# An order of first transfers, the rows of A-down turned later, and 16 products of zeros at the start of PE

### What is the reference?

```python
# layer 0: x (64, 32, 512)
x = x + (x @ base_weight.T + base_bias + (x @ A0[ids].T) @ B0[ids].T)
# layer 1: F = 1376, padded to 11 blocks of 128
gate = x @ W_gate.T + 0.5 * (x @ A_gate[ids1].T) @ B_gate[ids1].T
up   = x @ W_up.T   + 0.5 * (x @ A_up[ids1].T)   @ B_up[ids1].T
act  = silu(gate) * up
x = x + act @ W_down.T + 0.5 * (act @ A_down[ids1].T) @ B_down[ids1].T
```

### Which lines change?

- SP sends x0 behind the row numbers, then the second half of the first weight slice, the second slice, x2 and the constants; ACT sends the first half of the first weight slice, and x1 behind its table load.
- POOL gathers B0's rows ahead of those of A-gate and A-up; its last gather waits for gate_in[0] instead of gate_in[1], and no piece of SP waits for that last gather any more.
- The 11 transposes of A-down's rows go from the first layer into the second: four behind gu 0, four behind the rank products, three behind gu_weights(2, 1). Their splits on ACT and DVE go with them.
- PE begins with 16 products of zeros (128x128 by 128x256) into a bank that is overwritten later; DVE writes the zeros first of all.

```diff
...
 FOLDED = J - 2
+WARM = 16
...
         zeros = sb("zeros", [P, 1])
-        tick = sb("tick", [P, 6])
+        tick = sb("tick", [P, 5])
         ident = sb("ident", [P, P], F32R)
...
         aguT_bank = gu_bank[1:3]
-        adT_bank = gu_bank
+        adT_bank = [gu_bank[2], gu_bank[2], rank_bank]
         last_rank_bank = gu_bank[J % GURING]
...
-        gathered = sem("gathered")
+        gathered, warm_ready = sem("gathered"), sem("warm_ready")
         zeroed, row_ready, ident_ready = sem("zeroed"), sem("row_ready"), sem("ident_ready")
...
+            def load_x(i):
+                sp.dma_start(x_raw[:, slice(*X_CUTS[i])], t[f"x{i}"]).then_inc(x_in[i], 16)
             sp.dma_start(rows_sb[:], t["rows"]).then_inc(rows_in, 16)
-            sp.dma_start(w0_raw[:, 0, HALVES[0]], t["w0_first"][0]).then_inc(w0_first_in[0], 16)
+            load_x(0)
             sp.dma_start(w0_raw[:, 0, HALVES[1]], t["w0_first"][1]).then_inc(w0_first_in[1], 16)
             load_w0(1)
+            load_x(2)
+            sp.dma_start(const_sb[:], t["const"]).then_inc(const_in, 16)
             sp.wait_ge(gathered, 1)
...
             for n, (j, s, arrived) in enumerate(pieces):
-                if n in (0, 2, 4, 7):
-                    sp.wait_ge(gathered, {0: 2, 2: 4, 4: 5, 7: 6}[n])
+                if n in (0, 2, 4):
+                    sp.wait_ge(gathered, {0: 3, 2: 4, 4: 5}[n])
                 sp.dma_start(ffn_raw[:, j, s], t["ffn"][j, s]).then_inc(arrived, 16)
...
             issued(0)
+            gather(b0_raw[:], b0_in, t["b0"], ids0)
+            issued(1)
             gather(a_raw[:, 0:2 * H], agu_in, t["a_gu"], ids1)
-            issued(1)
-            gather(b0_raw[:], b0_in, t["b0"], ids0)
             issued(2)
...
             issued(4)
-            pool.wait_ge(gate_in[1], 16)
+            pool.wait_ge(gate_in[0], 16)
             gather(b_raw[:, cut:], b_in[1], t["b_rest"], ids1)
-            issued(5)
...
         def _(act):
-            for i, cut in enumerate(X_CUTS):
-                act.dma_start(x_raw[:, slice(*cut)], t[f"x{i}"]).then_inc(x_in[i], 16)
-            act.dma_start(const_sb[:], t["const"]).then_inc(const_in, 16)
+            act.dma_start(w0_raw[:, 0, HALVES[0]], t["w0_first"][0]).then_inc(w0_first_in[0], 16)
             act.wait_ge(zeroed, 1)
             nc.scalar.activation(silu_sb[0][:, 0:1], zeros[:], ACT.Silu)
+            act.dma_start(x_raw[:, slice(*X_CUTS[1])], t["x1"]).then_inc(x_in[1], 16)
...
                 nc.scalar.copy(w0_tile(0)[0][:, own], w0_raw[:, 0, own]).then_inc(w0_hi_ready, 1)
-                x_split(half)
+                if half == 0:
+                    x_split(0)
             w0_split(1)
+            x_split(1)
             x_split(2)
...
             w0_split(3)
+            t_split(1)
             act.wait_ge(b0_in, 16)
             nc.scalar.copy(bw_hi[:], b0_raw[:]).then_inc(bw_hi_ready, 1)
-            t_split(1)
             agu_split(0)
...
             wgu_split(0, 0)
-            ad_split(0)
             wgu_split(0, 1)
...
-            ad_split(1)
-            ad_split(2)
             wgu_split(1, 0)
             wgu_split(1, 1)
-            ad_split(3)
-            ad_split(4)
-            bgu_split(0)
+            ad_split(0)
             wgu_split(2, 0)
+            wgu_split(2, 1)
             act.wait_ge(rankgu_done, 1)
...
             nc.scalar.copy(ranklo_sb[:], parts[:, :, 1]).then_inc(ranklo_ready, 1)
-            wgu_split(2, 1)
-            bgu_split(1)
+            ad_split(1)
+            ad_split(2)
+            bgu_split(0)
             for s in range(2):
...
                 nc.scalar.copy(tgu_hi[:, s], tgu_raw[:, s]).then_inc(tgu_hi_ready, 1)
+            bgu_split(1)
             bgu_split(2)
+            ad_split(3)
+            ad_split(4)
             wd_split(0)
...
+            nc.vector.memset(f32(tgu_lo[:, 0]), 0.0).then_inc(warm_ready, 1)
             nc.vector.memset(zeros[:], 0.0).then_inc(zeroed, 1)
...
                 rest(lo[:, own], w0_raw[:, 0, own], hi[:, own]).then_inc(w0_lo_ready, 1)
-                x_rest(half)
+                if half == 0:
+                    x_rest(0)
             w0_rest(1)
+            x_rest(1)
             x_rest(2)
...
             w0_rest(3)
-            dve.wait_ge(bw_hi_ready, 1)
-            rest(bw_lo[:], b0_raw[:], bw_hi[:]).then_inc(bw_lo_ready, 1)
             dve.wait_ge(rank0_done, 1)
...
             t_rest(1)
+            dve.wait_ge(bw_hi_ready, 1)
+            rest(bw_lo[:], b0_raw[:], bw_hi[:]).then_inc(bw_lo_ready, 1)
             agu_rest(0)
...
             wgu_rest(0, 0)
-            ad_rest(0)
             wgu_rest(0, 1)
...
-            ad_rest(1)
-            ad_rest(2)
             wgu_rest(1, 0)
             wgu_rest(1, 1)
-            ad_rest(3)
-            ad_rest(4)
-            bgu_rest(0)
+            ad_rest(0)
             wgu_rest(2, 0)
+            wgu_rest(2, 1)
             dve.wait_ge(ranklo_ready, 1)
...
             nc.vector.tensor_tensor(ranksum_sb[:], parts[:, :, 0], ranklo_sb[:], ALU.add).then_inc(ranksum_ready, 1)
+            ad_rest(1)
+            ad_rest(2)
             dve.wait_ge(ranksum_ready, 1)
...
                 last.then_inc(tgu_raw_ready, 1)
-            wgu_rest(2, 1)
+            bgu_rest(0)
             for s in range(2):
...
             bgu_rest(2)
+            ad_rest(3)
+            ad_rest(4)
             wgu_rest(3, 0)
...
+            def spin(count):
+                for _ in range(count):
+                    mm(gu_bank[1][:, 0:TOK], tgu_lo[:, 0, 0:P], tgu_lo[:, 0], start=True, stop=True)
+            pe.wait_ge(warm_ready, 1)
+            spin(WARM)
             w0_tiles(0, range(0, 2))
...
             w0_rows(KT - 1, 1)
-            pe.wait_ge(ad_in, 16)
-            ad_transposes(0, 4)
-            pe.wait_ge(agu_lo_ready, 1)
-            ad_transposes(4, 8)
             pe.wait_ge(bw_lo_ready, 1)
...
             b_rows(3, l0_done)
-            pe.wait_ge(agu_lo_ready, 2)
-            ad_transposes(8, J)
-            pe.wait_ge(ad_lo_ready, 1)
...
             last.then_inc(wgu_used, 2)
-            pe.wait_ge(ad_lo_ready, 3)
+            pe.wait_ge(agu_lo_ready, 2)
+            pe.wait_ge(ad_in, 16)
+            ad_transposes(0, 4)
             gu_weights(1, 0)
...
             last.then_inc(rankgu_done, 1)
+            pe.wait_ge(ad_lo_ready, 1)
+            ad_transposes(4, 8)
             gu_weights(1, 1)
-            pe.wait_ge(ad_lo_ready, 5)
+            pe.wait_ge(ad_lo_ready, 3)
             gu_weights(2, 0)
             gu_weights(2, 1)
+            pe.wait_ge(ranksum_ready, 1)
+            ad_transposes(8, J)
             pe.wait_ge(tgu_lo_ready, 2)
```

### What does the profiler show before the change?

How to read it: one execution, slowest core, us unless ns; L and a number is a source line. 1 busy time by engine, 2 the same in 40 slices (tenths; PEclk the granted TensorE clock), 3 DMA queues, 4 the chain that set the end, 5 groups by cost and what they waited for, 6 DMA issues and landing times.

```text
span 88.7 us, 1974 instructions; the slowest of 8 cores (87.9 to 88.7 us)
## 1 busy us (share of the span) xinstructions
PE 77.5 (87%) x619; PEld 76.3 (86%) x619; DVE 51.8 (58%) x109; ACT 44.6 (50%) x101; POOL 6.7 (8%) x16
## 2 busy tenths in 40 slices
PE   0007999959999999799999999999999999999970
PEld 0006899959999999699999999999999999999960
DVE  2022555476995395899999919868292421625330
ACT  0633624387890575768977728274470503433140
POOL 0098600000400000000000000000000000000000
DMA  0779999999529789999999920000000000000014
GB/s 1 159 203 285 218 336 288 296 303 369 211 74 337 201 269 302 362 305 315 296 349 343 368 107 4 0 0 7 0 4 0 0 0 0 0 7 0 0 68 168
DMA packets 7513, 14.54 MB, mean 164 GB/s; under 512 B 976, under 2 KB 2000, under 8 KB 7376
## 3 DMA queue, kind: packets, MB, share of 16 engines
q1 hardware_dynamic: 6192, 10.36, 36.7%
q0 software_dynamic: 736, 3.47, 12.5%
q10 hardware_dynamic: 576, 0.59, 2.9%
HBM read 13.90 MB, written 0.52 MB: 163 GB/s over the span
## 4 chain that ended last, share of the span: by engine, by line
PE 56%; DMA 28%; POOL 5%; issue 4%; POOLq 1%; DVE 1%; ACT 1%; SPq 0%; DVEq 0%; ACTq 0%
PE gu_bank L547 34%; DMA ffn_raw<-ffn_dram 25%; PE out_bank L547 20%; POOL a_raw L217 3%; DMA rows_sb<-rows_dram 3%; PE rank_bank L547 2%; POOLq L51 1%; POOL b_raw L217 1%; ACT wgu_hi L258 1%; POOL tick L221 1%; DVE x_raw L541 1%; DVE h_raw L417 0%; ACT silu_sb L285 0%; SPq L206 0%; DVE rows_sb L433 0%
## 5 line engine op out<-in xcount | busy, mean ns | idle before, releaser
L547 PE MATMUL gu_bank<-x_parts,wgu_hi 128*128 128x256 f32 x176 | 25.3, 284 | 0.5 <-DVE h_raw L417 0.5
L547 PEld LDWEIGHTS gu_bank<-x_parts,wgu_hi 128*128 128x128 f32 x176 | 23.0, 192 | 0.7 <-issue 0.7
L547 PE MATMUL out_bank<-h_parts,wd_hi 128*128 128x256 f32 x88 | 16.4, 283 | 0.0
L384 DVE TENSOR_TENSOR wgu_lo<-ffn_raw,wgu_hi 128x512 fp32r<-128x512 f32 x22 | 15.1, 689 | 2.0 <-ACT wgu_hi L258 1.3
L547 PE MATMUL gu_bank<-x_parts,wgu_lo 128*128 128x256 f32 x88 | 15.2, 284 | 0.0
L258 ACT CAST wgu_hi<-ffn_raw 128x512 fp32r<-128x512 f32 x22 | 13.6, 622 | 1.2 <-DMA ffn_raw<-ffn_dram 1.1
L547 PEld LDWEIGHTS out_bank<-h_parts,wd_hi 128*128 128x128 f32 x88 | 13.7, 192 | 0.0
L547 PEld LDWEIGHTS gu_bank<-x_parts,wgu_lo 128*128 128x128 f32 x88 | 12.6, 192 | 0.0
L547 PE MATMUL out_bank<-h_parts,wd_lo 128*128 128x256 f32 x44 | 12.5, 283 | 0.0
L417 DVE TENSOR_TENSOR h_raw<-gu_bank,silu_sb 128x256 f32<-128x256 f32 x11 | 4.6, 422 | 11.6 <-ACT silu_sb L285 11.6
L285 ACT ACTIVATE silu_sb<-gu_bank 128x256 f32<-128x256 f32 x11 | 4.2, 381 | 13.7 <-PE gu_bank L547 13.7
(11 more groups left out here) (105 smaller groups left out, 117.4 us busy)
## 6 DMA issues: line engine op xcount, KB each, us to landing
ffn_raw<-ffn_dram SPq DMA_DIRECT2D x33, 256.0 KB, 10.5
w_raw<-w_dram SPq DMA_DIRECT2D x3, 256.0 KB, 7.1
x_raw<-x_dram ACTq DMA_DIRECT2D x2, 128.0 KB, 3.4
w_raw<-w_first_dram SPq DMA_DIRECT2D x2, 128.0 KB, 5.0
x_raw<-x_dram ACTq DMA_DIRECT2D x1, 256.0 KB, 6.2
out_dram<-x_raw SPq DMA_DIRECT2D x1, 256.0 KB, 2.3
out_dram<-x_raw SPq DMA_DIRECT2D x2, 128.0 KB, 1.8
mask_sb<-mask_dram SPq DMA_DIRECT2D x1, 128.0 KB, 8.3
```

The costliest lines, as they stand in the source:

```text
L384: return nc.vector.tensor_tensor(lo, raw, f32(hi), ALU.subtract)
L547: return nc.tensor.matmul(out, w, v, start=start, stop=stop, skip_group_check=True)
```

### How long did it take before?

| | before |
|---|---|
| time, median of 3 runs | 91.17 us (91.11 to 91.39) |
| the profiled execution: its own time, its span | 90.28 us, 88.7 us |
| PE busy | 77.5 us (87%) |
| DVE, ACT, POOL busy | 51.8, 44.6, 6.7 us |
| PE waits: for the first x_hi; for the second half of the first weight slice | 6.5 us; 0.5 us |
| PE waits: for the gathered rows of A-down; for h_raw | 0.9 us; 0.5 us |
| PE busy from 40 to 84 us | 44.0 us of 44.0 |
| share of the 16 DMA engines in 20 to 25, 25 to 30, 30 to 35 us | 0.70, 0.78, 0.91 |
| granted TensorE clock, all stretches | 1.00 |

### What happened to the run time?

The edit cost 3.3% of the run time.

| | before | changed |
|---|---|---|
| first chip, median of 4 runs each | 91.28 us (91.11 to 91.66) | 97.23 us (94.92 to 99.23) |
| ratio there, 95% interval | | 1.0328 (1.0204 to 1.0452) |
| the profiled execution: its own time, its span | 90.28 us, 88.7 us | 95.25 us, 93.7 us |
| spans of the eight cores in it | 87.9 to 88.7 us | 90.8 to 93.7 us |
| mean granted clock of the cores | 0.998 to 1.00 | 0.963 to 1.00 |

The kernel became slower by about 3%. Two of the four changed runs took 99.2 us, with mean clocks of 0.82 to 0.90 on two to four cores of one die for a reason that no run here shows; the ratio compares undisturbed runs alone, which are the one at 94.92 us and a further one at 93.75 us that the median doesn't hold.

The account below looks back on a forecast made before the run. PE never stops from 36.5 us, so that block's start, set by PE's first-layer work and the second layer's weight pieces, bounds the time. Gain 1.8 - 0.8 + 0.5 = 1.5 us; forecast 89.6 us, range 88.4 to 90.7.

Parts of the forecast that it names:

- The first layer frees time on PE: First layer on PE: A-down's transposes leave (0.93 us idle, about 0.84 us work), products run at 0.12 us; some 3 us freed.
- The second layer's first product at 21.3 instead of 23.1: Start of the second layer on PE, after the first layer's rank products and DVE's queue of splits: 1.8 us earlier.
- The transposes come back inside the second layer, 0.8 us more: Second layer on PE: the eleven transposes of A-down add 0.8 us over what stood there before.
- The 0.5 us wait for h_raw goes: Second layer on PE: the wait for h_raw disappears, a gain of 0.5 us.
- That last piece would not bind any more: Second layer's weight transfers: pieces fill the 20 to 30 us hole (about 2.6 us), the last landing near 31.5, not 34.1.
- The rival to which I gave 0.11: Second layer: late third up piece holds ACT and tgu, PE idles about a microsecond, late A rows; 91.9 us, slower 0.11.

Follow-up runs that it names:

- a run of 94.31 us: The changed kernel as it is, run again beside the kernel before at 90.88 us; 94.81 us (94.31 to 99.22, 4 runs), ratio 1.0439.

### Why was the prediction wrong?

I forecast 89.6 us and a gain. The change costs 3 to 4%, and **the main cause is that the transposes of A-down's rows, with their splits on ACT and DVE, were moved into the second layer**. With that one part of the change alone the kernel took 93.26 us against 90.29; with all of the change but that part, 90.26 us.

- **The first layer frees time on PE: right.** The wait of 6.5 us for the first x went, as did the 0.93 us wait for A-down's rows. The products behind the zeros ran at nearly full pace: in the profiled core four of them took 0.54 us from start to start, 0.99 before. The bias-and-rank products, forecast at 18.5 us, began at 17.6 to 18.6. PE was done with the first layer at 19.9 us on the slowest core, 3 us earlier, and at 20.5 to 20.9 on the others, about 2 us earlier.
- **"The second layer's first product at 21.3 instead of 23.1": wrong, and this step failed first.** It came at 22.0 to 23.3 us on the eight cores, 22.7 to 23.5 before. I had counted the gathered A rows and the queue of splits as the limit, and not the first up piece, though the product needs its split. That piece landed at 21.0 us on the slowest core, 12.6 us after its issue, with the DMA engines busy at a share of 1.0. PE waited 1.2 to 3.1 us for it. Of the 1.8 us that I booked, 0.2 came, by the mean of the middle cores (22.7 us, 22.9 before). With the gather of A-down's rows and those behind it held back until the first gate piece had landed, the second layer began at 20.1 to 22.2 us: what competes with the piece has a part in its landing. But the rows of A-down then came late, PE waited 1.8 to 2.8 us for them, and the kernel took 96.06 us.
- **"The transposes come back inside the second layer, 0.8 us more": mis-sized, the largest error.** I counted their time on PE. Measured with the move alone, the way from the second layer's first product to where PE never stops grew from 12.7 to 15.67 us, 3.0 us: 1.25 us of transposes (0.25 us of it had stood just ahead of that product), 0.4 us of waiting for their splits before a bank can be written again, and 1.24 us on ACT.
- **"The 0.5 us wait for h_raw goes": wrong.** It grew to 1.0 us on every core. Before, that wait hung on the landing of a weight piece at 34.1 us, the gate piece of the fourth block. After, it hangs on ACT: two splits of A-down that need the last transposes stand ahead of the down split, two weight splits and the first silu. The down split had started 9.4 us behind the second layer's first product; with the move alone it started 13.0 us behind it.
- **That last piece would not bind any more: right.** With the gate on POOL's last gather gone the DMA engines were busy at a share of 1.0 from 20 to 30 us, and from 30 us on ACT waits for no piece on any core. It bought nothing, since ACT's own queue took its place.
- **Not in the forecast at all: the granted clock.** On three of eight cores of the profile it fell to 0.50 (1.2 GHz of 2.4) after PE had stood still for 2.2 to 3.1 us, and the next 24 products took 4.4 to 5.5 us for 3.11. The same stretch took 4.6 us on two cores of a run of 94.31 us. With 16 more products of zeros in that wait all cores kept 1.00 from 20 to 30 us, and the time was 93.19 us, without a run over 93.4. The Trainium skill, "TensorE: Matmul & The Clock Gate", section "HAM oscillation — how this bites in real kernels", tells of a kernel in which the waits for data between two bursts of products throttle the engine again, so that the next burst starts at the half rate; the trace agrees on these cores (0.50 behind the 3.1 us wait), while another kept 1.00 behind 2.7 us.
- **The zeros at the start bought nothing.** Without them the changed kernel took 93.89 us and the second layer began at 21.75 to 22.90 us, no later than with them. What the faster pace gave went into waits for transfers.
- **The rival to which I gave 0.11, a late third up piece that holds ACT, at 91.9 us,** had the direction right, but not the main cause. Its mechanism showed on cores 0, 3, 4 and 6, with the third gate piece: it landed at 28.3 to 29.4 us, ACT waited 1.5 to 2.3 us for it, and up to 1.0 us was lost before the gate-and-up rank products. These were not the slowest cores, and the 3.0 us that the moved work cost on all eight stood in neither forecast.

What is left open: the 3.0 us are shown for the move as a whole, and their parts are read from one trace. The zeros were never run with the old order of transfers, nor the new order without them in a kernel with the transposes in their old place; together they changed nothing (90.26 us against 90.29). And no run tells why the clock fell on some cores and not on others with waits as long.

### What carries over to other kernels?

Work that fills a wait is free where it stands. Before it is moved ask two things: what PE will wait for in its old place (here the up piece at 21.0 us, so almost nothing was gained), and which queues carry its followers in the new one (here two splits ahead of the first silu on ACT, 1.24 us for 0.34 us of transposes). And when a stretch becomes faster, look at the next operand's landing, not only at the one whose wait was removed.

### What did the runs show of the hardware?

- Products of zeros bring PE to full pace as others do: on core 5 of the changed kernel the 16 took 0.224 us each (1.61 to 5.20 us), and real products from 9.96 us on 0.135 us each, where the kernel before needed 0.25 until 12.2 us, and that under a recorded 1.00. So the recorded clock of the first microseconds does not tell the pace; the distance between starts does.
- With zeros ahead and a wait behind them some cores fall back early: with 16 zeros at the start and 16 more ahead of the second layer, four cores show 0.78 to 0.87 from 5 to 12 us. Without zeros the record stays at 1.00 there, though it did so at half the pace too.
- A wait's length alone does not decide whether the clock falls: core 0 of the changed kernel without zeros fell after 1.9 us, core 2 of the changed kernel kept 1.00 after 2.7 us.
